# First loads of two operands in alternating pieces, gates' tanh moved back, and the experts' rows weighed in one VectorE operation

### What is the reference?

```python
x = x + tanh(g_xattn[0]) * attention(layernorm(x), ctx_1024, mask, ...)   # 16 heads of 32, 722 context rows per batch
x = x + tanh(g_ffn[0]) * experts(layernorm(x), ...)

def attention(h, ctx, mask, ...):
    q, k, v = h @ Wq.T + bq, ctx @ Wk.T + bk, ctx @ Wv.T + bv
    return softmax(q k^T / sqrt(32) + mask) v @ Wo.T + bo

def experts(x, ...):                       # 8 experts, the best 2 for each token
    gate = softmax(x @ gate_w + gate_b);  vals, ids = top_k(gate, 2)
    h = gelu(x @ w1 + b1);  h = gelu(h @ w2 + b2);  y = h @ w3 + b3
    return sum(vals * y[ids])
```

### What was edited?

1. **Loads.** Wk's halves and the halves of the first 362 context columns are issued in turn: Wk half 0, context chunks 0 and 1, Wk half 1, context chunks 2 and 3. Each context piece has a semaphore of its own. The gates' two loads move behind the second 360 columns. The bytes are the same; there is one DMA more.
2. **Tanh.** ACT's two tanh and the table load behind them move from the head of its stream to behind `keys_high` of the first half, ahead of `rstd_start(0, 0)`.
3. **Weighing.** DVE computes the weighed b3 (weight times b3) into `weighed_b3` once b3 is there (`weigh_b3`, `early_b3`, and a line in `small_result`), and then weight times y plus `weighed_b3` from PSUM into `y_sb` in one operation (`results`, `small_result`, `early_result`). POOL's multiply is gone; POOL waits for `y_weighed` and issues its DMA. `weigh_b3` waits for `carried_step` (POOL's copy of the weights), and `results` for `rows_added` of the block before, since DVE now writes `y_sb`. `load_b3`, `load_small_b3`, `output` and `small_output` wait for `y_weighed` in place of `y_biased`.

```diff
-        sp.dma_start(gates_raw[:, 0:1], spread(g_x, P)).then_inc(gates_loaded, 16)
-        sp.dma_start(gates_raw[:, 1:2], spread(g_f, P)).then_inc(gates_loaded, 16)
-        load_weights(wo_sb, wk, raw_loaded[0])
-        load_ctx(0, 0)
-        sp.dma_start(bk_sb[:], bk).then_inc(bk_loaded, 16)
-        load_weights(wq_sb, wv, raw_loaded[1])
-        load_ctx(0, 1)
+        def load_first_ctx(k, loaded):
+            src = batch_rows(ctx_in, 0).rearrange("(c p) t -> p c t", p=P)
+            sp.dma_start(ctx_raw[0][:, 2 * k:2 * k + 2, :], src[:, 2 * k:2 * k + 2, 0:EVEN]).then_inc(loaded, 16)
+
+        load_weights(wo_sb, wk, raw_loaded[0], 0)
+        load_first_ctx(0, first_ctx_loaded)
+        load_weights(wo_sb, wk, raw_loaded[0], 1)
+        load_first_ctx(1, ctx_loaded[0])
+        sp.dma_start(bk_sb[:], bk).then_inc(bk_loaded, 16)
+        for k in range(2):
+            load_weights(wq_sb, wv, raw_loaded[1], k)
+        load_ctx(0, 1)
+        sp.dma_start(gates_raw[:, 0:1], spread(g_x, P)).then_inc(gates_loaded, 16)
+        sp.dma_start(gates_raw[:, 1:2], spread(g_f, P)).then_inc(gates_loaded, 16)
...
-            act.wait_ge(ctx_loaded[half], 16 * n + 16)
+            if n == 0 and piece == 0:
+                act.wait_ge(first_ctx_loaded, 16)
+            else:
+                act.wait_ge(ctx_loaded[half], 16 * n + 16)
...
-        act.wait_ge(gates_loaded, 32)
-        nc.scalar.activation(gate_x[:], gates_raw[:, 0:1], ACT.Tanh).then_inc(gates_ready, 1)
-        nc.scalar.activation(gate_f[:], gates_raw[:, 1:2], ACT.Tanh).then_inc(gates_ready, 1)
-        nc.scalar.preload_act_table_set("natural_log_exp_and_others")
...
         keys_high(PRO, 0, 3, 0)
+        act.wait_ge(gates_loaded, 32)
+        nc.scalar.activation(gate_x[:], gates_raw[:, 0:1], ACT.Tanh).then_inc(gates_ready, 1)
+        nc.scalar.activation(gate_f[:], gates_raw[:, 1:2], ACT.Tanh).then_inc(gates_ready, 1)
+        nc.scalar.preload_act_table_set("natural_log_exp_and_others")
         rstd_start(0, 0)
...
-            sp.wait_ge(y_biased, NSMALL + TPB * n)
+            sp.wait_ge(y_weighed, NSMALL + TPB * n)
...
                 pool.wait_ge(carried_step, 2 * n + 2)
-                pool.wait_ge(y_biased, NSMALL + TPB * n + t + 1)
                 go()
-                nc.gpsimd.tensor_scalar(y_sb[:, t, :], y_biased_sb[:, t, :], weight[:, t:t + 1], None,
-                                        ALU.mult).then_inc(y_weighed, 1)
                 pool.wait_ge(y_weighed, NSMALL + TPB * n + t + 1)
...
-        def bias_rows(n):
+        def weigh_b3(n):
+
             dve.wait_ge(b3_loaded, 16 * (NSMALL + n) + 16)
+            dve.wait_ge(carried_step, 2 * n + 2)
             for t in range(TPB):
+                nc.vector.tensor_scalar(weighed_b3[:, t, :], b3_sb[:], weight[:, t:t + 1], None, ALU.mult
+                                        ).then_inc(b3_weighed, 1)
+
+        def results(n):
+            for t in range(TPB):
+                dve.wait_ge(b3_weighed, NSMALL + TPB * n + t + 1)
                 dve.wait_ge(y_ready, NSMALL + TPB * n + t + 1)
-                if t == 0:
-                    dve.wait_ge(y_weighed, NSMALL + TPB * n)
-                nc.vector.tensor_tensor(y_biased_sb[:, t, :], y_bank[t][:], b3_sb[:], ALU.add).then_inc(y_biased, 1)
+                dve.wait_ge(rows_added, 16 * (NSMALL + TPB * (n - 1) + t + 1))
+                nc.vector.scalar_tensor_tensor(y_sb[:, t, :], y_bank[t][:], weight[:, t:t + 1], weighed_b3[:, t, :],
+                                               ALU.mult, ALU.add).then_inc(y_weighed, 1)
...
-            bias_rows(n)
+            weigh_b3(n)
+            results(n)
...
-        def small_bias(j):
+        def small_result(j):
+            t = j % 2
             dve.wait_ge(b3_loaded, 16 * j + 16)
+            dve.wait_ge(small_carried, 2 * j + 2)
+            nc.vector.tensor_scalar(weighed_b3[:, t, :], b3_sb[:], weight[:, t:t + 1], None, ALU.mult
+                                    ).then_inc(b3_weighed, 1)
+            dve.wait_ge(b3_weighed, j + 1)
             dve.wait_ge(y_ready, j + 1)
             if j >= 2:
-                dve.wait_ge(y_weighed, j - 1)
-            nc.vector.tensor_tensor(y_biased_sb[:, j % 2, :], y_bank[j % 2][:], b3_sb[:], ALU.add).then_inc(y_biased, 1)
+                dve.wait_ge(rows_added, 16 * (j - 1))
+            nc.vector.scalar_tensor_tensor(y_sb[:, t, :], y_bank[t][:], weight[:, t:t + 1], weighed_b3[:, t, :],
+                                           ALU.mult, ALU.add).then_inc(y_weighed, 1)
...
```

More of the change, by code:

```diff
@@ L69 @@
 Routed = namedtuple("Routed", "table_step rows_scattered x1_stored spare_filled")
-Early = namedtuple("Early", "rows xt h1 h2 w biases b3 y_biased y number weight "
+Early = namedtuple("Early", "rows xt h1 h2 w biases b3 weighed_b3 y number weight "
                    "rows_loaded w_loaded bias_loaded b3_loaded transposed copied first raw first_gelu second second_gelu "
-                   "y_ready y_added_bias carried weighed rows_added")
+                   "y_ready b3_weighed y_weighed carried rows_added")
 def build(nc, x, ctx_in, mask, g_x, g_f, wq, bq, wk, bk, wv, bv, wo, bo,
@@ L173, in early_block @@
     weight = place("early_weight", [P, TPB])
-    y_biased = place("early_y_biased", [P, TPB, D])
+    weighed_b3 = place("early_weighed_b3", [P, TPB, D])
     y = place("early_y", [P, TPB, D])
-    return Early(rows, xt, h1, h2, w, biases, b3, y_biased, y, number, weight,
+    return Early(rows, xt, h1, h2, w, biases, b3, weighed_b3, y, number, weight,
                  sem("early_rows_loaded"), [[sem(f"early_w{i}_half_{k}_loaded") for k in range(2)] for i in (1, 2, 3)],
@@ L484, in spread, with load_weights @@
             return src.rearrange("(a n) -> a n", a=1).broadcast_to([rows, src.shape[0]])
[L486 to L490, removed]
+        def load_weights(dst, src, loaded, k):
+            rows = slice(k * D // 2, (k + 1) * D // 2)
+            sp.dma_start(dst[:, 2 * k:2 * k + 2, :],
+                         src[rows, :].rearrange("(t p) n -> p t n", p=P)).then_inc(loaded[k], 16)
+        def load_first_ctx(k, loaded):
[9 more added lines that the diff above has]
+        load_ctx(0, 1)
         sp.dma_start(gates_raw[:, 0:1], spread(g_x, P)).then_inc(gates_loaded, 16)
         sp.dma_start(gates_raw[:, 1:2], spread(g_f, P)).then_inc(gates_loaded, 16)
-        load_weights(wo_sb, wk, raw_loaded[0])
-        load_ctx(0, 0)
-        sp.dma_start(bk_sb[:], bk).then_inc(bk_loaded, 16)
-        load_weights(wq_sb, wv, raw_loaded[1])
-        load_ctx(0, 1)
         sp.dma_start(bv_sb[:], spread(bv, TT)).then_inc(bv_loaded, 16)
@@ L1675, in experts @@
     gelu = behind("gelu", [P, 2, BLOCK])
-    y_biased_sb = behind("y_biased_sb", [P, TPB, D])
+    weighed_b3 = behind("weighed_b3", [P, TPB, D])
     y_sb = behind("y_sb", [P, TPB, D])
@@ L1888, in early_add @@
         def early_add(t):
[L1889 to L1892, removed]
+            pool.wait_ge(early.y_weighed, t + 1)
             if t > 0:
@@ L2006, in small_output @@
             if j >= 2:
-                pe.wait_ge(y_biased, j - 1)
+                pe.wait_ge(y_weighed, j - 1)
             else:
-                pe.wait_ge(early.y_added_bias, j + 1)
+                pe.wait_ge(early.y_weighed, j + 1)
             for k in range(HT):
@@ L2181, in small_copy, with early_b3, early_result @@
                                   xt_bank[j % 2][:].rearrange("p (c s) -> p c s", c=DT)).then_inc(small_xt, 1)
[L2183 removed]
+        def small_result(j):
+            t = j % 2
             dve.wait_ge(b3_loaded, 16 * j + 16)
+            dve.wait_ge(small_carried, 2 * j + 2)
+            nc.vector.tensor_scalar(weighed_b3[:, t, :], b3_sb[:], weight[:, t:t + 1], None, ALU.mult
+                                    ).then_inc(b3_weighed, 1)
+            dve.wait_ge(b3_weighed, j + 1)
             dve.wait_ge(y_ready, j + 1)
             if j >= 2:
[L2187 to L2192 removed]
+                dve.wait_ge(rows_added, 16 * (j - 1))
+            nc.vector.scalar_tensor_tensor(y_sb[:, t, :], y_bank[t][:], weight[:, t:t + 1], weighed_b3[:, t, :],
+                                           ALU.mult, ALU.add).then_inc(y_weighed, 1)
+        def early_b3():
+            dve.wait_ge(early.b3_loaded, 16)
+            for t in range(TPB):
+                nc.vector.tensor_scalar(early.weighed_b3[:, t, :], early.b3[:], early.rows[:, t, D + 1:D + 2], None,
+                                        ALU.mult).then_inc(early.b3_weighed, 1)
+        def early_result(t):
+            dve.wait_ge(early.b3_weighed, TPB)
             dve.wait_ge(early.y_ready, t + 1)
[L2194 to L2197 removed]
+            nc.vector.scalar_tensor_tensor(early.y[:, t, :], y_bank[t][:], early.rows[:, t, D + 1:D + 2],
+                                           early.weighed_b3[:, t, :], ALU.mult, ALU.add).then_inc(early.y_weighed, 1)
+        early_b3()
+        early_result(0)
         small_copy(0)
[L2199 removed]
```

(1 more changed line is left out.)

23 lines of the change are left out of this document (7 added, 16 removed).

### What did one profiled run look like?

How to read it: one execution, slowest core, us unless ns; L and a number is a source line. 1 busy time by engine, 2 the same in 40 slices (tenths; PEclk the granted TensorE clock), 3 DMA queues, 4 the chain that set the end, 5 groups by cost and what they waited for, 6 DMA issues and landing times.

```text
span 1851.0 us, 39860 instructions
## 1 busy us (share of the span) xinstructions
PE 1812.3 (98%) x15568; PEld 1574.2 (85%) x15568; DVE 1032.7 (56%) x2849; ACT 904.1 (49%) x1708; POOL 171.2 (9%) x195
## 2 busy tenths in 40 slices
PE   7999999999999999999998999999999999999996
PEld 6788888888888888888887778988899999999996
DVE  4556666666666666666666420000477777777772
ACT  3455655565555556555655521221455555555551
POOL 1100000000000000000000020110111111111111
PEclk9999999999999999999999999999999999999998
DMA  6793121212121111112105179987566666666661
GB/s 223 271 328 100 31 57 37 62 31 55 40 60 32 44 51 44 45 36 62 37 19 177 62 275 398 370 311 288 164 205 211 212 208 205 211 213 209 209 198 36
DMA packets 114396, 269.76 MB, mean 146 GB/s; under 512 B 14388, under 2 KB 32820, under 8 KB 114257
## 3 DMA queue, kind: packets, MB, share of 16 engines
q1 hardware_dynamic: 99792, 225.46, 36.4%
q0 software_dynamic: 14464, 42.35, 8.4%
HBM read 221.10 MB, written 46.66 MB: 145 GB/s over the span
## 4 chain that ended last, share of the span: by engine, by line
PE 96%; DVE 1%; ACT 1%; DMA 1%; issue 0%; SPq 0%; POOL 0%; DVEq 0%; POOLq 0%
PE bank_rows L1958 21%; PE bank_rows L602 15%; PE bank_rows L590 14%; PE bank_rows L2001 9%; PE bank_rows L642 8%; PE bank_rows L1973 6%; PE bank_rows L632 4%; PE bank_rows L653 4%; PE bank_rows L620 3%; PE bank_rows L2014 3%; PE bank_rows L666 3%; PE bank_rows L729 2%; PE bank_rows L715 1%; PE bank_rows L656 1%; PE bank_rows L2025 1%; PE bank_rows L1933 1%
## 5 line engine op out<-in xcount | busy, mean ns | idle before, releaser
L968 ACT ACTIVATE probs<-probs,neg_max 100x722 f32<-100x722 f32 x248 | 220.6, 890 | 91.6 <-DVE neg_max L1246 91.6
L1239 DVE CUSTOM_DVE_ANT_0 probs<-bank_rows,mask_sb 100x361 f32<-100x361 f32 x496 | 234.9, 530 | 24.8 <-PE bank_rows L632 20.5
L2136 DVE TENSOR_TENSOR w_low<-stage,w_high 128x1024 fp32r<-128x1024 f32 x176 | 213.8, 1225 | 46.4 <-ACT w_high L2069 46.2
L973 ACT ACTIVATE p_t<-bank_rows 121x600 f32<-121x600 f32 x256 | 171.9, 671 | 90.7 <-PE bank_rows L642 84.4
L1958 PE MATMUL bank_rows<-h_high,w_low 128*128 128x256 f32 x704 | 199.4, 283 | 0.0
L1958 PE MATMUL bank_rows<-h_high,w_high 128*128 128x256 f32 x704 | 199.4, 283 | 0.0
L1958 PE MATMUL bank_rows<-h_low,w_high 128*128 128x256 f32 x704 | 199.3, 283 | 0.0
L2069 ACT ACTIVATE w_high<-stage 128x1024 fp32r<-128x1024 f32 x176 | 183.4, 1056 | 28.0 <-DMA stage<-in_L_ffn_w 28.0
L590 PE MATMUL bank_rows<-ctx_high,wk_high 128*128 128x360 f32 (+1 forms) x512 | 184.1, 360 | 11.9 <-DVE ctx_low L1204 11.6
L642 PEld LDWEIGHTS bank_rows<-ident,probs 100*121 100x121 f32 x1488 | 159.2, 156 | 40.0 <-issue 16.9
L2092 ACT ACTIVATE gelu<-bank_rows,biases 128x256 f32<-128x256 f32 x176 | 82.2, 473 | 219.5 <-PE bank_rows L1958 212.2
(11 more groups left out here) (236 smaller groups left out, 3606.7 us busy)
## 6 DMA issues: line engine op xcount, KB each, us to landing
stage<-in_L_ffn_w SPq DMA_DIRECT2D x176, 512.0 KB, 4.2
plain_w<-in_L_ffn_w SPq DMA_DIRECT2D x17, 2048.0 KB, 14.7
plain_w<-in_L_ffn_w SPq DMA_DIRECT2D x7, 4096.0 KB, 14.3
expert_in_rows<-filling POOLq DMA_DIRECT2D x8, 3341.0 KB, 14.3
ctx_raw<-in_ctx SPq DMA_DIRECT2D x16, 724.0 KB, 5.4
ctx_raw<-in_ctx SPq DMA_DIRECT2D x16, 720.0 KB, 4.9
xs_sb<-expert_in_rows SPq DMA_DIRECT2D x11, 514.0 KB, 4.9
b_sb<-in_L_ffn_b SPq DMA_DIRECT2D x19, 256.0 KB, 5.1
```

Source lines behind the costliest of these rows:

```text
L968: nc.scalar.activation(p, p, ACT.Exp, bias=neg_max[:, h:h + 1], scale=-1.0, accum_out=exp_sum[:, h:h + 1]).then_inc(probs_ready, 1)
L973: nc.scalar.activation(p_t[:, h % HQ, :, :].rearrange("t (k i) s -> t k (i s)", k=2), bank_rows[0:TT, 4:6, 0:3 * S], ACT.Copy).then_inc(pt ...
L1239: nc.vector.tensor_tensor_reduce(out=probs_of(b, g)[:, q, at], in0=score_bank[q][0:S, 0:HALF], in1=mask_sb[:, at], scale=-1.0, scalar=BIG, ...
L2136: nc.vector.tensor_tensor(lo, src, hi.bitcast(F32), ALU.subtract).then_inc(chunk_lo[which], 1)
```

### What were the times without the change?

| | us |
|---|---|
| median of 3 runs | 1853.62 |
| the 3 runs | 1853.62, 1852.41, 1854.34 |
| the profiled execution | 1852.72 |
| its span, first to last instruction | 1851.0 |
| busy PE, DVE, ACT, POOL | 1812.3, 1032.7, 904.1, 171.2 |

### What did the forecast say?

PE was taken to bound the kernel (96% of the chain), so only start and end could pay: 3.65 + 1.7 = 5.35 us off the mean of 1853.27 gave 1847.9 us, range 1846.0 to 1850.5.

### What happened to the run time?

Run time stayed within half a per cent, down by 0.33%.

The changed kernel took 1847.3 us (median of 8 runs, 1846.28 to 1849.09), the kernel before 1853.92 beside it (8 runs, 1851.94 to 1855.03): a ratio of 0.9967, 95% interval [0.9956, 0.9978], that is 4.1 to 8.2 us faster. The forecast was 1847.9. The profiled executions, 1846.98 and 1852.72, differ by 5.74 us, and that is the number which the trace can be asked about.

A forecast was written before the change was run, and what follows sets the result against it.

The forecast's parts named there:

- Start, the landing: Kernel's start: Wk's first half lands at 4.5, between 4.09 and 4.87.
- PE's start: PE's first matmul comes at 7.9, 3.65 us earlier, between 3.3 and 4.1.
- The terms behind the landing: Kernel's start: splitting passes of ACT and DVE and the step to the first matmul take 3.38 us after landing.
- Start, the rate: PE's first matmuls: at the low rate, 0.30 us each, the first twelve last until 11.5.
- No wait behind the front halves: After PE's first twelve matmuls: back halves are split by 10.9, 0.6 us ahead of need at the worst.
- tanh and gates covered: Kernel's start: moved steps cost nothing; `rstd` comes some 1.4 us later than it would, with over 5 us of cover.
- (a): Start: rate rises at the same moment of the run, the 3.65 us are worth 2.1; 1849.5 us; chance 0.12.
- (b): Start: first context piece lands with the second, only the issue's 0.93 us is won; 1850.6 us; chance 0.15.
- The experts' blocks at nothing: Between big blocks: DVE's added 1.2 us is hidden in 2.5 us free, so it costs nothing.
- rival (c): Between big blocks: DVE becomes late beyond 4.6 us, each further us costs 11 us; run slower; chance 0.05.
- End: Kernel's end: first closing DMA issued 1.7 us earlier, the second moves along; between 1.5 and 2.0.
- The sum: Whole kernel: start 3.65 and end 1.7 together win 5.35 us.

The follow-up runs named there:

- e1: Loads in turn with gates and tanh moved, experts' blocks left as in the kernel before: 1850.34 us, ratio 0.9980 to the kernel before.
- e10: The changed kernel with 8 dummy matmuls in PE's 2.0 us wait between queries and scores: 1848.96 us, ratio 0.9970 to the kernel before.
- e12: The changed kernel itself, run again: 1847.19 us, ratio 0.9966 to the kernel before.
- e9: The changed kernel with 14 dummy matmuls on PE ahead of its first key matmul: 1845.87 us, ratio 0.9959 to the kernel before.
- e8: The changed kernel with Wk and the context's first half in four pieces, two key tiles split ahead of Wv: 1847.16 us, ratio 0.9967 to the kernel before.
- e7: The changed kernel with an unread DVE sum over 18 times b3 added per big block: 1918.71 us, ratio 1.0356 to the kernel before.
- e6: The changed kernel with an unread DVE sum over 7 times b3 added per big block: 1850.25 us, ratio 0.9986 to the kernel before.
- e2: The weighing on DVE alone, with loads and tanh as in the kernel before: 1851.70 us, ratio 0.9992 to the kernel before.
- e3: The kernel before with only gate loads and tanh moved back, loads uncut: 1851.81 us, ratio 0.9991 to the kernel before.
- e4: The kernel before with loads cut and in turn, gates and tanh still at the head: 1851.62 us, ratio 0.9989 to the kernel before.

### Why the prediction held, step by step

- **Start, the landing.** Forecast 4.5, between 4.09 and 4.87. The profiled execution had 4.84, at the bound where only the issue's shift counts; e1, e10 and e12, with the same loads, had 4.53, 4.61 and 4.60 (0.79 + 3.74 in e1's chain). So the middle was fair, and the profiled execution the latest of four. PE's start: 7.9 forecast, 8.22, 7.90, 7.98 and 7.97 measured. The terms behind the landing were right to 0.1: 8.22 - 4.84 = 3.38, the forecast's sum.
- **Start, the rate.** The forecast took the low rate as equally long in both. It was 1.7 us shorter in the profiled execution and gave 0.65; e12's took 5.13 for its 18 matmuls, e1's 5.03, and gave 0.15 to 0.25. The missed term was the size of this spread: from the first matmul to the rise it was 4.6 us before, 2.9 after, and 2.9 to some 5.6 over all the kernels here. So it was luck that the start came so near its forecast in that execution: PE started 0.32 later than forecast, and an unforecast 0.65 covered it.
- **No wait behind the front halves; tanh and gates covered.** Both right: split by 10.33 against 10.9, no wait of PE there, and `rstd` moved by the full 3.98. One step was off without effect: one table load of 1.28 stands at the tanh, not two.
- **Rivals (a) and (b).** The rate rose at 11.1, not 16.1, so (a) fell; e9 (6.7) and e8 (11.0, 5.4 us behind PE's start) show that neither a fixed moment nor a fixed delay holds. The Trainium skill (TensorE: Matmul & The Clock Gate, Part 1) has the throttled state as default, which activity releases, checked independently of the kernel's start; the moments from 6.7 (e9) to 16.1 agree. (b) fell too: the context's first piece was split by ACT straight behind Wk's.
- **The experts' blocks at nothing, rival (c).** Right in the result: blocks 46.34 apart. The cover was larger than I said in a steady block (5.8 us free in e7 beyond the change, against 4.6) and smaller in the second to fifth, where e6's 3.88 us already cost 0.2 to 0.9 us a block. So (c)'s threshold, worked out on one late block, was not the one that would have decided. Its price was too low too: PE's wait takes about half as much again by the clock.
- **End.** 1.70 forecast, 1.70 to the first issue, and 0.18 more from a shorter landing, which varied between 4.71 and 5.00 over the runs.
- **The sum.** 5.35 against 5.74 of the profiled executions (0.33 more from the start with its rate, 0.18 more from the end, 0.1 less between them). The medians differ by 6.6, and 5.74 lies inside their interval; no run here places the 0.9 between the two.

### What carries over to other kernels?

Where the first matmul needs two operands, load the first piece of both ahead of the second piece of either, and put nothing in front of them, not even a load of a few bytes: here two of them came with longer transfers, not only with later issues. Cut further only after asking what comes next: here the clock's rise, the next pieces' landing and the following split each took over within a microsecond. And a margin between two stages is to be read at the tightest repetition, the first blocks, not at a late steady one.

### What did the runs show of the hardware?

- With two gate loads of one value per partition issued ahead, the flight of the 724 KB behind them was 0.80 us longer (6.93 in the kernel before and 7.01 in e2, 6.13 without them in e3).
- From PE's first matmul to the high rate (matmuls of 362 columns 0.30 us apart, then 0.17) it took between 2.9 us (after, e3) and 5.6 (e4, where the first 18 took 5.77), at a granted clock that reads 1.00 all the while.
- A PE wait of 4 us between big blocks is followed by a granted clock of 0.83 to 0.91 over 20 us (e7), and the blocks grow by 6 to 7 us, so that a stall costs half as much again.
- Waits of about 2 us or less lie near short stretches at a granted clock of 0.50, whose number differs between runs (3.6 to 10.4 us lost in all). With the largest of these waits in the first 80 us filled, one came at 59.5 all the same (e10).
